# Value weights loaded and split in two halves, key copies moved to ScalarE, and GpSimd's weight differences put behind normalised rows

**Profile.** How to read it: one execution, slowest core, us unless ns; L and a number is a source line. 1 busy time by engine, 2 the same in 40 slices (tenths; PEclk the granted TensorE clock), 3 DMA queues, 4 the chain that set the end, 5 groups by cost and what they waited for, 6 DMA issues and landing times.

```text
span 295.1 us, 6253 instructions
## 1 busy us (share of the span) xinstructions
PE 276.8 (94%) x2157; PEld 238.8 (81%) x2157; DVE 190.4 (65%) x605; ACT 161.0 (55%) x350; POOL 96.2 (33%) x144
## 2 busy tenths in 40 slices
PE   1999999799989999999999999999999999999996
PEld 0477876588878787888988898889779899999986
DVE  2798969578899998446767477637767532432106
ACT  2394339878867767332652544777336321666470
POOL 1168004558865444000571113100102710155520
PEclk9999999999999999999999999999999999999999
DMA  7792100079900000090000000000000158811132
GB/s 182 223 306 25 5 0 2 1 202 264 175 17 2 1 2 0 7 317 4 0 2 0 0 3 0 1 2 0 2 0 12 45 189 260 243 36 40 38 98 71
DMA packets 20430, 20.49 MB, mean 69 GB/s; under 512 B 2001, under 2 KB 14953, under 8 KB 20400
## 3 DMA queue, kind: packets, MB, share of 16 engines
q1 hardware_dynamic: 18992, 18.09, 22.2%
q0 software_dynamic: 1120, 1.88, 3.0%
q10 hardware_dynamic: 288, 0.13, 0.2%
HBM read 15.86 MB, written 4.24 MB: 68 GB/s over the span
## 4 chain that ended last, share of the span: by engine, by line
PE 69%; DVE 17%; issue 4%; POOL 4%; DMA 2%; ACT 2%; SPq 0%; DVEq 0%; POOLq 0%
PE bank L1257 12%; PE bank L1436 10%; PE bank L1230 7%; PE bank L1231 7%; PE bank L1232 7%; PE bank L1417 5%; PE bank L1424 5%; DVE xhat_sb L914 4%; PE bank L1215 3%; DVE sum_sb L851 3%; PE bank L1175 3%; POOL p_sb L649 2%; DMA ctx_tok_sb<-in_ctx 2%; PE bank L1186 2%; DVE negmax_sb L840 2%
## 5 line engine op out<-in xcount | busy, mean ns | idle before, releaser
L792 ACT ACTIVATE hT_sb<-bank,cols_sb 128x512 f32<-128x512 f32 x72 | 48.7, 688 | 57.9 <-PE bank L1232 57.4
L649 POOL TENSOR_TENSOR p_sb<-p_sb,recip_sb 128x480 f32<-128x480 f32 x32 | 31.6, 987 | 45.5 <-DVE recip_sb L854 45.5
L1152 DVE SCALAR_TENSOR_TENSOR x_sb<-bank,wts_sb,x_sb 128x128 f32<-128x128 f32 x96 | 27.1, 344 | 24.8 <-PE bank L1436 16.9
L1257 PEld LDWEIGHTS bank<-we_sb,hT_sb 128*128 128x128 f32 x320 | 37.3, 192 | 1.3 <-issue 0.5
L1257 PE MATMUL bank<-we_sb,hT_sb 128*128 128x128 f32 x320 | 38.0, 276 | 0.0
L701 POOL TENSOR_TENSOR rstd_sb<-veps_sb,minus_half_sb 128x4 f32<-128x4 f32 (+1 forms) x11 | 11.0, 998 | 64.3 <-DVE veps_sb L906 64.0
L1436 PE MATMUL bank<-w_sb,hT_sb 128*128 128x128 f32 x256 | 31.5, 276 | 0.0
L1436 PEld LDWEIGHTS bank<-w_sb,hT_sb 128*128 128x128 f32 x256 | 30.4, 192 | 1.2 <-issue 0.4
L802 ACT ACTIVATE p_sb<-bank,bias_t_sb 128x128 f32<-128x128 f32 x60 | 17.0, 369 | 16.4 <-PE bank L1417 16.4
L692 POOL DMA_INDIRECT ys_hbm<-w_kv_sb,targets_sb x15 | 14.4, 957 | 30.8 <-DVE w_kv_sb L823 30.5
L1186 PE MATMUL bank<-ident_sb,p_sb 128*120 128x128 f32 x128 | 19.7, 279 | 3.1 <-POOL p_sb L649 2.8
(11 more groups left out here) (215 smaller groups left out, 602.3 us busy)
## 6 DMA issues: line engine op xcount, KB each, us to landing
xs_hbm<-col_rows_sb SPq DMA_DIRECT2D x1, 2145.0 KB, 16.6
we_sb<-in_L_ffn_We SPq DMA_DIRECT2D x1, 2048.0 KB, 8.9
w_sb<-in_L_ffn_We SPq DMA_DIRECT2D x8, 256.0 KB, 3.3
w_after_sb<-in_L_ffn_We SPq DMA_DIRECT2D x7, 256.0 KB, 3.6
w_kv_sb<-in_L_xattn_w_kv SPq DMA_DIRECT2D x2, 512.0 KB, 6.7
w_sb<-in_L_ffn_w SPq DMA_DIRECT2D x1, 1024.0 KB, 10.8
w_kv_sb<-xs_hbm SPq DMA_DIRECT2D x15, 65.0 KB, 3.2
x_sb<-in_x SPq DMA_DIRECT2D x1, 512.0 KB, 7.2
```

Source lines behind the costliest of these rows:

```text
L649: nc.gpsimd.tensor_tensor(p0[j % 4], p0[j % 4], recip0[:, j % 2, :].unsqueeze(2) .broadcast_to([128, HG, SK]), ALU.mult).then_inc(probs_re ...
L792: nc.scalar.activation(hT[:, u % 2, c, :], ps(item)[:, :], ACT.Relu if n == 1 else ACT.Silu, bias=cols[:, col:col + 1]).then_inc(read(item ...
L1152: last = nc.vector.scalar_tensor_tensor(out=x[:, b, :], in0=ps(key)[:, C * i:C * (i + 1)], scalar=w, in1=x[:, b, :], op0=ALU.mult, op1=ALU ...
L1257: last = nc.tensor.matmul(ps(key)[:, C * i:C * (i + 1)], hT[:, unit_at[(n, p, e)] % 2, c, 128 * i:128 * (i + 1)], we2[:, e, c, :], start=( ...
```

**Starting point.**

| what | before |
|---|---|
| median of 3 runs (lowest to highest) | 296.71 us (296.35 to 296.98) |
| the profiled execution's own time | 296.79 us |
| its span in the profile | 295.1 us |
| PE busy | 276.8 us (94%) |
| DVE busy | 190.4 us (65%) |
| ACT busy | 161.0 us (55%) |
| POOL busy | 96.2 us (33%) |

**Computes.**

```python
def _L0_xattn_ref(x, context, ln_gamma, ln_beta, w_q, w_kv, w_out, b_out, gate):
    xn = _layernorm(x, ln_gamma, ln_beta)
    q = (xn @ w_q).reshape(B, SQ, NUM_HEADS, DIM_HEAD)
    kv = context @ w_kv
    k, v = jnp.split(kv, 2, axis=-1)
    ...
    scores = jnp.einsum('bqhd,bkhd->bhqk', q * SCALE, k)
    attn = jax.nn.softmax(scores, axis=-1)
    out = jnp.einsum('bhqk,bkhd->bqhd', attn, v).reshape(B, SQ, INNER)
    out = out @ w_out + b_out
    return out * jnp.tanh(gate[0])

x = x + jnp.tanh(g_xattn[0]) * _L0_xattn_ref(_layernorm(x, axis=-1), ctx_1024, ...)
x = x + jnp.tanh(g_ffn[0]) * _L0_ffn_ref(_layernorm(x, axis=-1), ...)
x = x + jnp.tanh(g_xattn[1]) * _L1_xattn_ref(_layernorm(x, axis=-1), ctx_1024, ...)
x = x + jnp.tanh(g_ffn[1]) * _L1_ffn_ref(_layernorm(x, axis=-1), ...)
```

**Change tried.** The order of the first stage is another one: two value products stand ahead of the second context transposes, and the row transposes of the first half stand behind three key chunks, not four. The value weights come in two transfers with a semaphore each, and products and casts wait for their own half. ScalarE copies both halves of the first four key chunks. GpSimd's first difference of the key weights waits for the first normalisation's first half, its second for the first half of the second normalisation, and those of the query weights for the second half.

```diff
     def one_by_one(items):
         return [[item] for item in items]
 
-    schedule += [("ctxT", 0), ("split", "w_v", 0), ("split", "w_v", 1), ("ctxT", 1)]
-    schedule += [("v0", 0, 0), ("v0", 0, 1), ("stats", X0, 0), ("v0", 1, 0), ("v0", 1, 1)]
-    schedule += [("split", "w_k", 0), ("xhat", X0, 0), ("stats", X0, 1), ("v0", 2, 0), ("v0", 2, 1)]
-    schedule += [("stats", X0N, 0), ("split", "w_k", 1), ("xhat", X0, 1), ("v0", 3, 0), ("v0", 3, 1)]
-    schedule += [("cols",), ("xhat", X0N, 0), ("stats", X0N, 1), ("v0", 4, 0), ("v0", 4, 1)]
-    schedule += [("split", "w_q", 0), ("xhat", X0N, 1), ("split", "w_q", 1)]
+    schedule += [("ctxT", 0), ("split", "w_v", 0), ("v0", 0, 0), ("v0", 1, 0), ("split", "w_v", 1), ("ctxT", 1)]
+    schedule += [("v0", 0, 1), ("v0", 1, 1), ("stats", X0, 0), ("v0", 2, 0), ("v0", 2, 1)]
+    schedule += [("xhat", X0, 0), ("split", "w_k", 0), ("stats", X0, 1), ("v0", 3, 0), ("v0", 3, 1), ("cols",)]
+    schedule += [("stats", X0N, 0), ("xhat", X0, 1), ("v0", 4, 0), ("v0", 4, 1)]
+    schedule += [("xhat", X0N, 0), ("split", "w_k", 1), ("stats", X0N, 1)]
+    schedule += [("xhat", X0N, 1), ("split", "w_q", 0), ("split", "w_q", 1)]
     schedule += [("v0", b, p) for b in range(5, B) for p in range(2)]
     for c in range(CH):
         schedule += [("k0", c, p) for p in range(2)]
-        schedule += {3: [("xT", 0, 0)], 4: [("xT", 0, 1)], 7: [("xbias", 0)]}.get(c, [])
+        schedule += {2: [("xT", 0, 0)], 4: [("xT", 0, 1)], 7: [("xbias", 0)]}.get(c, [])
 
 
     schedule += [("q0", c, 0) for c in range(CH)]
...
 
 
     def by_scalar(item):
+        if item[0] == "k0":
+            return item[2] == 1 or item[1] < 4
         return item[0] == "v0" or item[2] == 1 or (item[0] == "q0" and item[1] % 2 == 1)
 
 
...
 
 
         loaded = {}
-        for name in ("ctx_0", "ctx_1", "x", "w_v", "w_k", "w_q", "w_out", "cols", "w1", "w2", "we1", "we2", "wqkv1",
+        for name in ("ctx_0", "ctx_1", "x", "w_k", "w_q", "w_out", "cols", "w1", "w2", "we1", "we2", "wqkv1",
                      "router", "rows", "b_out", "gates", "be1", "xs_clear"):
             loaded[name] = sem(f"loaded_{name}")
+        loaded_w_v = [sem(f"loaded_w_v{p}") for p in range(2)]
         zeroed = sem("zeroed")
         ident_ready = sem("ident_ready")
         consts_ready = sem("consts_ready")
...
                 sp.dma_start(dst, src).then_inc(loaded[name], 16)
 
             load(ctx_tok[:, 0:HB], t["ctx_1024"][0:HB].rearrange("b s c -> s b c"), "ctx_0")
-            load(w_kv[:, INNER:], t["L0_xattn_w_kv"][:, INNER:], "w_v")
+            for p in range(2):
+                at = slice(INNER + INNER // 2 * p, INNER + INNER // 2 * (p + 1))
+                sp.dma_start(w_kv[:, at], t["L0_xattn_w_kv"][:, at]).then_inc(loaded_w_v[p], 16)
             load(ctx_tok[:, HB:B], t["ctx_1024"][HB:B].rearrange("b s c -> s b c"), "ctx_1")
             load(x[:], t["x"].rearrange("b s c -> s b c"), "x")
             load(w_kv[:, 0:INNER], t["L0_xattn_w_kv"][:, 0:INNER], "w_k")
...
                         raw, hi, lo = parts[item[1]]
                         at = split_cols(*item[1:])
                         pool.wait_ge(hi_ready, splits)
+                        if item[1:] == ("w_k", 0):
+                            pool.wait_ge(xhat0_ready, 1)
+                        elif item[1:] == ("w_k", 1):
+                            pool.wait_ge(xhat_ready, 1)
+                        elif item[1:] == ("w_q", 0):
+                            pool.wait_ge(xhat_ready, 2)
                         nc.gpsimd.tensor_tensor(lo[:, at], raw[:, at], hi[:, at].bitcast(F32), ALU.subtract) \
                             .then_inc(lo_ready_pool, 1)
                     if item == ("split", "w_q", 1):
...
                     name, i = item[1:]
                     raw, hi, lo = parts[name]
                     at = split_cols(name, i)
-                    wait_loaded(act, name)
+                    if name == "w_v":
+                        act.wait_ge(loaded_w_v[i], 16)
+                    else:
+                        wait_loaded(act, name)
                     nc.scalar.copy(hi[:, at], raw[:, at]).then_inc(hi_ready, 1)
                 elif kind == "v0":
                     _, b, p = item
                     copy_out(item, v0[:, b, H // 2 * p:H // 2 * (p + 1), 0:DH],
                              ps(item)[0:SK, :].rearrange("p (h d) -> p h d", d=DH))
-                elif kind == "k0" and item[2] == 1:
+                elif kind == "k0" and by_scalar(item):
+                    _, c, p = item
                     if not gates_done:
                         gates_done = True
                         wait_loaded(act, "gates")
                         nc.scalar.activation(tanhs[:], gates[:], ACT.Tanh).then_inc(tanh_ready, 1)
-                    copy_out(item, kT[:, item[1], KHALF:2 * KHALF], ps(item)[:, 0:KHALF])
+                    copy_out(item, kT[:, c, KHALF * p:KHALF * (p + 1)], ps(item)[:, 0:KHALF])
                 elif kind == "q0" and by_scalar(item):
                     _, c, p = item
                     wait_full(act, item)
...
                             .then_inc(lo_ready_dve, 1)
                 elif kind == "cols":
                     copy_out(item, cols[:], ps(item)[:, 0:ROWS])
-                elif kind == "k0" and item[2] == 0:
+                elif kind == "k0" and not by_scalar(item):
                     copy_out(item, kT[:, item[1], 0:KHALF], ps(item)[:, 0:KHALF])
                 elif kind == "q0" and not by_scalar(item):
                     wait_full(dve, item)
...
                         last = nc.vector.tensor_scalar(xhat[:, b, :], src[:, b, :], mv[:, b, 0:1],
                                                        rstd[:, b:b + 1], ALU.subtract, ALU.mult)
                     if n == X0:
-                        link(last)
+                        last.then_inc(xhat0_ready, 1)
+                        dve.wait_ge(xhat0_ready, p + 1)
                     else:
                         last.then_inc(xhat_ready, 1)
                 elif kind == "xT":
...
                     last = nc.tensor.transpose(dst[:, 0:ROWS], col_rows, ident[0:ROWS, 0:ROWS])
                 elif kind == "v0":
                     _, b, p = item
-                    first("w_v")
+                    if b == 0:
+                        pe.wait_ge(loaded_w_v[p], 16)
                     wait_read(pe, ("ctxT", b // HB))
                     if b < 2:
 
```

More of the change, by code:

```diff
@@ L472, in flamingo_kernel @@
         rstd_ready = sem("rstd_ready")
+        xhat0_ready = sem("xhat0_ready")
         xhat_ready = sem("xhat_ready")
```

**Outcome.** The kernel needs nearly the same time, 0.43% less.

| what | before | changed |
|---|---|---|
| median (lowest to highest), same session | 296.90 us (296.35 to 297.10) | 295.46 us (295.21 to 295.80) |
| ratio to before, 95% interval | 1 | 0.9957 (0.9946 to 0.9969) |
| the profiled execution's own time | 296.79 us | 295.41 us |
| its span | 295.1 us | 293.7 us |
| start of the first scores in the profile | 41.14 us | 39.70 us |

The account below looks back on a forecast made before the run. VectorE's chain to the last normalised row was taken to bound TensorE's progress: starting 2.0 us later but shortened by 2.9 and 0.6 us, it gains about 1.6 us, less 0.2 us; 296.71 - 1.4 = 295.3 us, range 293.9 to 296.9.

Parts of the forecast that it names:

- The chain that sets the end: First row transposes: TensorE, some 2 us ahead, waits for VectorE's last normalised row and goes on near 26.1 us.
- The chain gets shorter by 2.9 us, and a variance step by 0.6 us: VectorE's second normalisations: without GpSimd's differences beside them 2.9 us go, and about 0.6 us of one variance step.
- allowance of 0.3 us for new waits: Last normalised row: ready near 25.6 us, or 25.9 us with 0.3 us allowed for new waits.
- The chain starts 2.0 us later: VectorE's second context copy: begins near 11.2 us, not 9.20, behind ScalarE's second weight cast and the difference needing it.
- the 0.83 us that the sum took for a pass: First two value products: two passes of 0.83 us each, lasting to 9.3 us.
- TensorE's early start: Value products start once the first context copy (5.7 us) is done and half the weights (estimated 6.0 us) has landed.
- both of TensorE's standstills: First 35 us: TensorE stands until the second context half lands, and 1.11 us behind a late key copy; the change moves both.
- its case for a slower kernel: Half of the weights lands no earlier than the whole; chain starts 3.5 us later, giving 297.5 us; slower 0.15.
- let ScalarE feed TensorE: Before the first row transposes: TensorE gets some 2 us ahead, fed by ScalarE's copies; no separate size given.
- The 0.2 us taken off for casts that meet differences: Casts of the row transposes: they now meet GpSimd's differences, taking 0.2 us off TensorE's gain of about 1.6 us.

Follow-up runs that it names:

- late start and two transfers: Changed kernel with both value weight casts and the second context transposes ahead of all value products, two transfers kept: 297.26 us, ratio 1.0019 (1.0000 to 1.0037).
- late start and one transfer: Changed kernel with both value weight casts and the second context transposes ahead of all value products, value weights in one transfer: 295.42 us, ratio 0.9948 (0.9930 to 0.9967).

**Why the prediction came out as it did.**

The main cause of the 1.3 us: VectorE's scalings of the normalised rows no longer run beside GpSimd's weight differences, so VectorE's chain to the last row is 3.3 us shorter, and TensorE waits less for what stands at its end. With GpSimd's three waits taken out of the changed kernel, and nothing else, it took 301.36 us, 1.65% more than the kernel before: the chain then was long again and still started 2.1 us later, and a lower clock of TensorE after the standstill cost 1.4 us in the profile. With them it takes 295.46 us, 0.43% less. The waits alone, put into the kernel before, ended TensorE's wait of 1.11 us behind a key copy: the first scores started 0.97 us earlier in the profile, where the whole change brought 1.44 us, and the time was 296.24 us, a ratio of 0.9981 (0.9966 to 0.9996).

In the profiles, one of each kernel, the other 0.5 us needs two parts of the change together. The first scores start at 39.70 us in the changed kernel, at 40.04 us with the key copies given back to VectorE, at 40.07 us with the start of before (one transfer of the value weights, both their casts and the second context transposes ahead of all value products), and at 40.17 us with GpSimd's waits alone. The times do not resolve these parts. The forecast, 295.3 us from 1.4 us of gain, held.

- **The chain that sets the end.** The prediction said that TensorE would come early to the first row transposes and wait there for the last normalised row, so that VectorE's chain from the second context copy to that row fixes the time. The profile after shows it: TensorE waits 1.24 us there and goes on at 26.33 us (26.1 us predicted). It reached the key chunks 1.9 us earlier than before (20.76 against 22.68 us), about as forecast. With the second cast moved ahead of the first products, the chain started 0.83 us earlier, the first scores started 0.83 us earlier, and the time fell to 294.42 us.
- **The chain gets shorter by 2.9 us, and a variance step by 0.6 us.** Held: the eight second scalings took 5.1 us before and 2.2 us after, and the variance step went from 0.77 to 0.17 us. From the second context copy to the last row the chain took 17.9 us before and 14.6 us after, 3.3 us less, where the forecast with its allowance of 0.3 us for new waits had 3.2. The Trainium skill's page "SBUF — State Buffer", section "Who interferes with whom", says that VectorE and GpSimd share a pair of ports which one of them holds for a whole instruction. The traces agree: four scalings took 1.12 us alone, 2.0 to 2.1 us beside one difference and 3.0 to 3.1 us beside two.
- **The chain starts 2.0 us later.** Right in kind, short in size: it started 2.3 us later (11.54 against 9.20 us). The two products took 3.74 us, not 3.3: the 0.83 us that the sum took for a pass is a mean over passes of 0.59 to 1.06 us, and the first ones are among the longer. The half of the value weights had landed by 5.11 us, not 6.0, which changed nothing, since TensorE waited for the context copy until 6.02 us.
- **TensorE's early start.** The prediction opened by saying that the change moves both of TensorE's standstills, as if both counted, and then let its sum go by the chain alone, where the early start is only a cost. The sum was nearer the truth. Starting at 6.02 us in place of 8.10 us is for the most part paid back in the wait for a chain that starts 2.3 us later: with the start of before and the rest of the change kept, the kernel took 295.42 us, a ratio of 0.9948 (0.9930 to 0.9967) to before, no more than the whole change, and its first scores came 0.37 us later in the profile. Where the second cast no longer held the chain back, the early start paid: 294.42 us, against 295.42 us with the start of before on the same chip.
- **What the two transfers do to the second context half.** The sum put this at nothing; only its case for a slower kernel has later transposes, there because half of the weights lands late, which it did not. In the profile of before, the second context half let its transposes start at 8.10 us; in the changed kernel TensorE loaded that half at 9.78 us, after a wait of 1.60 us for it. The first two products, which ended at 9.76 us, cover it. With a late start and two transfers the transposes started at 8.95 us and the kernel took 297.26 us; with a late start and one transfer, 8.06 us and 295.42 us.
- **The key copies.** The prediction let ScalarE feed TensorE without giving it a size. With the first halves of four key chunks given back to VectorE, these copies made the row transposes wait and the first scores start 0.34 us later (295.91 us). By the intervals of the times that difference is not resolved.
- **The 0.2 us taken off for casts that meet differences.** The meeting happened: a cast took 1.30 us beside the differences and 0.43 us alone. It cost TensorE nothing, since it had no need of the result until the query products, whose weights were loaded at 33.59 us, more than 4 us after the cast's end.

So the mechanism of the sum held, and its closeness to the measured time is in part luck: the chain started 0.3 us later than forecast, so that TensorE went on 0.2 us late, and the 0.2 us taken off for the casts was not needed. The range, 293.9 to 296.9 us, was so wide that no gain at all would have lain in it too.

**What to carry to other kernels.**

When two engines slow each other, put the instruction that nobody waits for behind the one that somebody waits for; the same work in another order gave 2% here, between 301.36 and 295.46 us. An earlier start is worth little while another chain sets the end; look at what the early work pushes back on that chain (here a cast and a difference ahead of one copy: 294.42 us once moved, not 295.46). Splitting a transfer brings its first part earlier and can bring the next tensor later.

**What the runs showed of the hardware.**

A wait can cost more than its length: without GpSimd's waits TensorE stood still for 3.98 us, after which the granted clock was 0.66 over 5 us (a mean of its two levels, 2.4 and 1.2 GHz) and eight passes came 0.40 us apart, not 0.22 us, for 1.4 us more; in the changed kernel a wait of 1.24 us left the clock at 1.00 in the stretches on both sides. The Trainium skill's page "TensorE: Matmul & The Clock Gate", section "HAM oscillation — how this bites in real kernels", tells of TensorE going back to its slower clock after long waits for data; here the trace agrees.

In all five profiles with the weights in two transfers TensorE could load the second context half only later (8.87 us at the earliest) than in the three with one (8.10 us at the latest). The second half of the weights was late too: in the two kernels whose cast waited for it, it came at 7.66 and 7.81 us, where one transfer had brought the whole by 6.56 to 6.76 us. What in the queue makes them late was not tried.

Where scalings and differences met, the price fell on VectorE: GpSimd's second key difference took 1.29 us both in the kernel before, with four scalings beside it, and in the changed one, with none.
